# Moving the gating multiply of the attention's output from VectorE to ScalarE and GpSimd, on one core of Trainium2

## The chip, the cores and the metric

The kernel runs on one core of one Trainium2 chip. The metric is the device time of one execution in microseconds (us), lower is better. TensorE is called PE here, VectorE DVE, ScalarE ACT, GpSimd POOL, and SP is SyncE, which issues most DMAs.

## The reference, cut to what matters

x has 8 sequences of 512 tokens with 128 features, all in float32. A linear attention (no softmax) of 16 heads and a routed feed-forward network with 8 experts both work on the normalised x, and their product is added to x:

```python
xn = layernorm(x)
# attention: q, k normalised per head, scores scaled by beta of the key's head, causal mask
scores = einsum('blhd,bthd->bhlt', l2norm(q), l2norm(k)) * beta * tril
s = einsum('bhlt,bthe->blhe', scores, v).reshape(B, L, D) @ Wo
# experts: eid = argmax(xn @ centroids.T), out = xn + alpha * ffn_of_expert(layernorm(xn))
g = silu(out_of_experts)
x = x + s * g
```

## The kernel before, in words

The 4096 tokens are 32 tiles (NT) of 128 tokens, four (TPS) to a sequence. The kernel has three stages. In the first, x is normalised and projected to q, k, v and beta (proj), and every token's expert is found. In the second, the tokens, sorted by expert through a table in HBM, go through the experts in 39 slots (SLOTS) of 128; the gates g are written back by token with indirect DMAs of GpSimd (L325), and GpSimd makes the first four (KB) outer products of the attention in between. SyncE then loads the gates into the tile row, one DMA per sequence (L269).

The third stage is the attention, with one tile after another. For tile n:

- GpSimd makes kv, the outer products of keys and values (L315), into one of four buffers; that of tile n waits until PE is done with that of tile n-4 (pre_ok).
- PE makes prefix, the causal sums of kv, by a matmul with a triangle, in two halves (L624, waits for kv and for m of tile n-2), between them the transpose of q (L637), and then the state for later tiles (L642, not for the fourth tile of a sequence).
- DVE multiplies prefix by q into m (L949), multiplies the state by a mask (L954, not for the fourth tile), and reduces m to attn (L956).
- PE turns attn into aT_ps and adds the product with the state (turn_output, L610 for the first tile of a sequence, else L612 and L615). ACT copies it to aT (L468), as it copied q's transpose to qT (L464).
- PE multiplies aT by Wo (output_product, L621). All products up to tile 28 go to one PSUM bank (7), those of tiles 29 to 31 to three banks that are free by then.
- DVE multiplies that product by the gates into row (gated_sums, L1001) and GpSimd adds the input into xin (add_input, L335); for the last tile (LAST = 1) DVE adds too (L1004). SyncE writes each finished tile out, in order (L275).

The order on each engine is written out by hand, and waits are counts of semaphores. PE's call attention(n) issues the sums of n, the output product of tile n-4 (LAG = 4) and the turn of tile n-1. The product of tile n waits for u_ok of tile n-1, as the bank has to be empty. DVE's loop gates tile n-4 after the reduce of tile n, and the last four after the loop. GpSimd adds tile n-9 after outer product n. ACT copies qT of n and aT of n-1. w2_sb holds the second weights of the experts, in the shape 128 x 8 x 4 x 128, that is 32 blocks of 128 columns; nothing reads it in the attention.

Of the kernel before, what the change touches and what calls it, by code (L numbers as in the profile page):

```python
# [8 lines left out]
ALU = mybir.AluOpType  # L9
# [4 lines left out]
D = 128  # L14
H, DH = 16, 8
SEQS, SEQ = 8, 512
NT = SEQS * SEQ // P
TPS = SEQ // P
# [13 lines left out]
RN, RALPHA, RSC2, RID, RS = 0, D, D + 1, D + 2, D + 3  # L32
# [10 lines left out]
LAG = 4  # L43
RG = 8
KB = 4
# [1 line left out]
AB = 6  # L47
SEQS_HALF = SEQS // 2

LAST = 1  # L50

GROUPS = (slice(0, TPS), slice(TPS, 3 * TPS), slice(3 * TPS, 6 * TPS), slice(6 * TPS, NT))
PLACED = 3 * TPS
# [2 lines left out]
def build(nc, x, wq, wk, wv, wo, wb, bb, cent, ln_g, ln_b, w1, b1, w2, b2, out):  # L56
# [6 lines left out]
    with ctx:  # L63
        def sb(name, shape, dt=F32):
            return ctx.enter_context(nc.sbuf_tensor(name, shape, dt))

        def sem(name):
            return ctx.enter_context(nc.semaphore(name))

        xin = sb("xin", [P, NT, D])  # L70
        row = sb("row", [P, NT, RS])
# [7 lines left out]
        w2_sb = sb("w2_sb", [P, E, FC, D])  # L79
# [42 lines left out]
        gate = xT[:, NT - RG:, :]  # L122
        logit = sb("logit", [P, NT, H])

        mx = sb("mx", [P, NT])
        mw = sb("mw", [P, PLACED])
        eq = sb("eq", [P, PLACED, E])
# [40 lines left out]
        s_ps = [bank[:, 7, 0:D]] * (NT - LAG + 1) + [bank[:, i, 0:D] for i in (4, 5, 0)]  # L168
# [12 lines left out]
            bv_ok v_ok q_ok tables_ok bias_ps_ok bias_ok scat_in pad_in  # L181
            kv_ok pre_ok m_ok red_ok qT_ps_ok qT_ok st_ps_ok st_ok aT_ps_ok aT_ok s_ps_ok
            xl_ok xlT_ps_ok xlT_ok hT_ps_ok hT_ok xb_ok y_ps_ok z_ok gate_ok
            u_ok o_ok last_ok out_in"""
        S = {n: sem(n) for n in names.split()}
        (w_in, small_in, bb_in, wo_in, ffn_in, iota_ok, const_ok, small_T, small_ok, dv,
         sums_ok, var_ok, rough_ok, ln_ok, xn_ok, xT_ps_ok, xT_ok, aff_ok, pj_ps_ok, pj_ok, sq_ok, sum_ok,
# [1 line left out]
         bv_ok, v_ok, q_ok, tables_ok, bias_ps_ok, bias_ok, scat_in, pad_in,  # L189
         kv_ok, pre_ok, m_ok, red_ok, qT_ps_ok, qT_ok, st_ps_ok, st_ok, aT_ps_ok, aT_ok, s_ps_ok,  # L190
         xl_ok, xlT_ps_ok, xlT_ok, hT_ps_ok, hT_ok, xb_ok, y_ps_ok, z_ok, gate_ok,
         u_ok, o_ok, last_ok, out_in) = S.values()
        x_in = [sem(f"x_in{i}") for i in range(len(GROUPS))]
        w1_in = [sem(f"w1_in{i}") for i in range(WR)]
        rows_in = [sem(f"rows_in{i}") for i in range(RL)]
# [1 line left out]
        gates_in = [sem(f"gates_in{i}") for i in range(SEQS)]  # L197
# [24 lines left out]
        def _(sp):  # L222
# [47 lines left out]
            for n in range(NT):  # L270
                if n < NT - LAST:
                    sp.wait_ge(o_ok, n + 1)
# [6 lines left out]
        def _(pool):  # L279
            g = nc.gpsimd  # L280
# [27 lines left out]
            def outer_product(n):  # L308
                if n % TPS == 0:
                    pool.wait_ge(v_ok, n // TPS + 1)  # L310
                if n >= KB:
                    pool.wait_ge(pre_ok, n - KB + 1)
                k3 = proj[:, n, CK:CK + D].rearrange("p (h d) -> p h d", d=DH)
                v3 = proj[:, n, CV:CV + D].rearrange("p (h e) -> p h e", e=DH)
                g.tensor_tensor(kv[:, n % KB, :].rearrange("p (h e d) -> p h e d", d=DH, h=H),  # L315
                                k3.unsqueeze(2).to_broadcast([P, H, DH, DH]),
                                v3.unsqueeze(3).to_broadcast([P, H, DH, DH]), ALU.mult).then_inc(kv_ok, 1)
# [10 lines left out]
            for s in range(SLOTS):  # L328
                write(s)
                if s >= OUTERS_FROM and s % 3 == 0 and (s - OUTERS_FROM) // 3 < KB:  # L330
                    outer_product((s - OUTERS_FROM) // 3)

            def add_input(n):
                pool.wait_ge(u_ok, n + 1)
                g.tensor_tensor(xin[:, n, :], row[:, n, RN:RN + D], xin[:, n, :], ALU.add).then_inc(o_ok, 1)  # L335
            for n in range(KB, NT):
                outer_product(n)
                if n >= KB + 5:
                    add_input(n - KB - 5)
            for n in range(NT - KB - 5, NT - LAST):  # L340
                add_input(n)

        @block.scalar
        def _(act):
            a = nc.scalar
# [120 lines left out]
            def out_aT(n):  # L466
                act.wait_ge(aT_ps_ok, n + 1)
                a.copy(aT[:, n % AB, :], aT_ps).then_inc(aT_ok, 1)  # L468

            def layernorm_2(s):  # L470
                act.wait_ge(rows_in[s % RL], 16 * (s // RL + 1))
                if s >= XB:
                    act.wait_ge(xlT_ps_ok, s - XB + 1)
                a.activation(xl[:, s % XB, :], rows[:, s % RL, RN:RN + D], ACT.Copy,
                             scale=rows[:, s % RL, RSC2:RSC2 + 1]).then_inc(xl_ok, 1)
# [32 lines left out]
            for n in range(NT):  # L508
                if n % TPS:
                    out_qT(n)  # L510
                if n:
                    out_aT(n - 1)
            out_aT(NT - 1)

        @block.tensor
        def _(pe):
# [100 lines left out]
            def output_product(n):  # L617
                pe.wait_ge(aT_ok, n + 1)
                if n and n < NT - LAG + 1:
                    pe.wait_ge(u_ok, n)  # L620
                t.matmul(s_ps[n], aT[:, n % AB, :], wo_sb[:, :], start=True, stop=True).then_inc(s_ps_ok, 1)  # L621

            def sums(n, half):
# [82 lines left out]
        def _(dve):  # L706
            v = nc.vector
# [287 lines left out]
                    normalise_queries(s - 2 - SEQS)  # L995

            def gated_sums(n):
                if n % TPS == 0:
                    dve.wait_ge(gates_in[n // TPS], 16)
                dve.wait_ge(s_ps_ok, n + 1)  # L1000
                v.tensor_tensor(row[:, n, RN:RN + D], s_ps[n], row[:, n, RN:RN + D], ALU.mult).then_inc(u_ok, 1)  # L1001
                if n >= NT - LAST:
                    dve.wait_ge(u_ok, n + 1)
                    v.tensor_tensor(xin[:, n, :], row[:, n, RN:RN + D], xin[:, n, :], ALU.add).then_inc(last_ok, 1)  # L1004

            for n in range(NT):
                attention(n)
                if n >= LAG:
                    gated_sums(n - LAG)
            for n in range(NT - LAG, NT):  # L1010
                gated_sums(n)


# [20 lines left out]
```

## Time and profile before

| | us |
|---|---|
| median of 3 runs | 251.47 |
| lowest and highest of them | 248.54, 251.61 |
| the profiled execution | 247.39 |
| span of the profiled execution | 245.6 |

The profile shows one execution. Its span goes from the first to the last recorded instruction; some 1.8 us of the execution lie around it. The times in the rows are microseconds from the start of the span. A row of the timeline has the start, the duration, the engine, line, operation, its output <- inputs, and how many instructions are merged in it (an x6 is six in a row); behind it, in brackets, the idle time of the engine before it and what ended that. PEld is the loading of weights on PE, which overlaps its matmuls.

### The profile page before, as it was taken

To read this page: it belongs to the slowest core of one execution; us is meant where nothing else is said; L and a number is where in the kernel's file an instruction comes from. 1 tells how busy PE (TensorE), PEld (TensorE's weight loads), DVE (VectorE), ACT (ScalarE), POOL (GpSimd) and SP (SyncE) were. 2 spreads that over 40 slices of the span, in tenths; PEclk is the share of its full clock that TensorE was granted. 3 is DMA by queue.
4 is the path that set the end of the run, shared out by engine and by line. 5 is a ranking of instruction groups with operands and counts; after the bars stand their busy time and mean duration, and the time that the engine had idled before them with its cause. 6 is when DMAs were issued, how large, how long until landed. Compare 5 with 4: busy or idle time off the path is not lost.

```text
span 245.6 us, 4846 instructions
## 1 busy us (share of the span) xinstructions
PE 222.6 (91%) x1321; PEld 167.7 (68%) x1321; DVE 199.5 (81%) x476; ACT 95.5 (39%) x283; POOL 147.6 (60%) x150
## 2 busy tenths in 40 slices
PE   4979998999289999999999989999999999999972
PEld 4826666559279999999999975455555555565542
DVE  5597871698859999976578885999999999899993
ACT  2244746789765744455444411111112111111110
POOL 3014375777400455654568887987878787788312
PEclk9977959999869999999999999999999999999999
DMA  6796011123736867597776400480010000100101
GB/s 192 200 279 196 12 55 33 56 79 109 225 77 194 229 187 215 156 266 211 206 200 179 123 22 26 137 207 21 23 32 24 21 21 24 32 23 21 33 24 55
DMA packets 29819, 27.18 MB, mean 111 GB/s; under 512 B 3736, under 2 KB 22611, under 8 KB 29792
## 3 DMA queue, kind: packets, MB, share of 16 engines
q1 hardware_dynamic: 26848, 22.37, 33.3%
q0 software_dynamic: 2272, 4.25, 5.1%
q10 hardware_dynamic: 672, 0.23, 0.4%
q8 instruction: 12, 0.20, 0.3%
q14 instruction: 15, 0.12, 0.2%
HBM read 19.96 MB, written 7.34 MB: 111 GB/s over the span
## 4 chain that ended last, share of the span: by engine, by line
PE 62%; DVE 22%; POOL 6%; issue 5%; DMA 2%; ACT 1%; DVEq 0%; SPq 0%; POOLq 0%
PE bank L661 14%; PE bank L670 14%; PE bank L624 12%; DVE m L949 8%; DVE attn L956 7%; POOL expert_rows L305 6%; PE bank L544 5%; PE bank L621 3%; PE bank L521 3%; PE bank L533 2%; PE bank L539 2%; PE bank L653 2%; PE bank L612 2%; DMA expert_rows<-row,pos_i 2%; PE bank L615 1%
## 5 line engine op out<-in xcount | busy, mean ns | idle before, releaser
L315 POOL TENSOR_TENSOR kv<-proj 128x1024 f32<-128x1024 f32 x32 | 62.3, 1955 | 12.1 <-PE bank L624 11.9
L325 POOL DMA_INDIRECT token_gates<-xT,rows x39 | 39.6, 1016 | 40.2 <-ACT xT L488 36.2
L624 PE MATMUL bank<-kv,tri 128*128 128x512 f32 x128 | 62.9, 593 | 0.0
L305 POOL DMA_INDIRECT expert_rows<-row,pos_i x32 | 31.3, 978 | 31.4 <-issue 16.8
L949 DVE TENSOR_TENSOR m<-bank,proj 128x1024 f32<-128x1024 f32 x32 | 39.0, 1220 | 6.0 <-PE bank L624 5.7
L670 PE MATMUL bank<-w_sb,hT 128*128 x312 | 41.6, 276 | 1.2 <-DVE z L979 1.0
L661 PE MATMUL bank<-xlT,w1s 128*128 128x128 f32 x312 | 41.2, 275 | 0.0
L670 PEld LDWEIGHTS bank<-w_sb,hT 128*128 128x128 f32 x312 | 37.9, 192 | 2.0 <-issue 2.0
L956 DVE TENSOR_REDUCE attn<-m 128x128 f32<-128x1024 f32 x32 | 38.7, 1210 | 0.3
L970 DVE TENSOR_TENSOR hT<-bank,nb_sb 128x512 f32<-128x512 f32 x39 | 26.9, 690 | 14.5 <-PE bank L661 13.0
L661 PEld LDWEIGHTS bank<-xlT,w1s 128*128 128x128 f32 x312 | 38.0, 192 | 0.3 <-ACT xlT L481 0.3
L468 ACT COPY aT<-bank 128x128 f32<-128x128 f32 x32 | 8.5, 265 | 59.5 <-PE bank L615 49.5
L481 ACT ACTIVATE xlT<-bank,gb 128x128 f32<-128x128 f32 x39 | 17.8, 457 | 33.1 <-PE bank L653 33.1
L544 PE MATMUL bank<-wcat,xT 128*128 128x400 f32 x64 | 29.1, 609 | 0.0
L624 PEld LDWEIGHTS bank<-kv,tri 128*128 128x128 f32 x128 | 20.0, 191 | 10.7 <-issue 10.7
L544 PEld LDWEIGHTS bank<-wcat,xT 128*128 128x128 f32 x64 | 13.8, 228 | 9.2 <-issue 4.0
L412 ACT COPY proj<-bank 128x400 f32<-128x400 f32 x32 | 15.3, 492 | 12.0 <-PE bank L544 11.8
L335 POOL TENSOR_TENSOR xin<-row,xin 128x128 f32<-128x128 f32 x31 | 13.3, 431 | 10.7 <-DVE row L1001 10.7
L621 PE MATMUL bank<-wo_sb,aT 128*128 128x128 f32 x64 | 13.7, 301 | 6.0 <-DVE row L1001 5.5
L962 DVE SCALAR_TENSOR_TENSOR xb<-b_bc,rows 128x128 f32<-128x128 f32 x39 | 19.1, 490 | 0.0
L621 PEld LDWEIGHTS bank<-wo_sb,aT 128*128 128x128 f32 x64 | 9.4, 189 | 13.7 <-issue 13.7
L521 PE MATMUL bank<-ident 128*128 128x128 f32 x52 | 9.7, 363 | 8.2 <-DMA expert_rows<-row,pos_i 5.1
(139 smaller groups left out, 312.1 us busy)
## 6 DMA issues: line engine op xcount, KB each, us to landing
w1s<-in_L_ffn_w SPq DMA_DIRECT2D x39, 256.0 KB, 3.2
rows<-expert_rows SPq DMA_DIRECT2D x39, 65.5 KB, 2.8
row<-token_gates SPq DMA_DIRECT2D x8, 256.0 KB, 5.1
out_dram<-xin SPq DMA_DIRECT2D x32, 64.0 KB, 1.5
xin<-in_L_attn_x SPq DMA_DIRECT2D x2, 512.0 KB, 6.8
xin<-in_L_attn_x SPq DMA_DIRECT2D x1, 768.0 KB, 8.0
token_gates<-xT,rows POOLq DMA_INDIRECT x39, 3.4
expert_rows<-pad_rows SPq DMA_DIRECT2D x8, 65.5 KB, 2.0
```

Of the source, the lines that this page charges most:

```text
L305: g.indirect_dma_start(table[:, :], bass.IndirectOffsetOnAxis(ap=pos_i[:, n:n + 1], axis=0), row[:, n, :], None).then_inc(scat_in, 16)
L315: g.tensor_tensor(kv[:, n % KB, :].rearrange("p (h e d) -> p h e d", d=DH, h=H), k3.unsqueeze(2).to_broadcast([P, H, DH, DH]), v3.unsqueez ...
L325: g.indirect_dma_start(gates[:, :], bass.IndirectOffsetOnAxis(ap=rows[:, s % RL, RID:RID + 1].bitcast(I32), axis=0), gate[:, s % RG, :], N ...
L544: t.matmul(bank[:, n % 4, 0:PW], xT[:, n, :], wcat[:, :], start=True, stop=True).then_inc(pj_ps_ok, 1)
L621: t.matmul(s_ps[n], aT[:, n % AB, :], wo_sb[:, :], start=True, stop=True).then_inc(s_ps_ok, 1)
L624: return t.matmul(prefix[:, n % 2, half * BANK:(half + 1) * BANK], tri[:, :], kv[:, n % KB, half * BANK:(half + 1) * BANK], start=True, st ...
L661: last = t.matmul(hT_ps[s % 4][:, c * P:(c + 1) * P], w1s[s % WR][:, c * P:(c + 1) * P], xlT[:, s % RB, :], start=True, stop=True)
L670: last = t.matmul(y_ps[s % 2], hT[:, s % RB, c, :], w2_sb[:, bass.ds(e, 1), c, :].rearrange("p o d -> p (o d)"), start=(c == 0), stop=(c = ...
L949: v.tensor_tensor(m[:, :].rearrange("p (h e d) -> p h e d", d=DH, h=H), prefix[:, n % 2, :].rearrange("p (h e d) -> p h e d", d=DH, h=H), ...
L956: v.tensor_reduce(attn[:, n % 2, :], m[:, :].rearrange("p (c d) -> p c d", d=DH), AX.X, ALU.add).then_inc(red_ok, 1)
L962: v.scalar_tensor_tensor(xb[:, s % XB, :], b2_bc[:, bass.ds(e, 1), :].rearrange("p o d -> p (o d)"), rows[:, s % RL, RALPHA:RALPHA + 1], r ...
L970: v.tensor_tensor(hT[:, s % RB, :, :], hT_ps[s % 4].rearrange("p (c t) -> p c t", c=FC), nb1_sb[:, bass.ds(e, 1), :].rearrange("p o c -> p ...
```

## The change

ACT gets one more copy per tile, from PSUM into out_sb, a view of w2_sb's memory (out_s), for tiles 0 to 28. GpSimd then does the gating multiply (gate_output) ahead of the outer product and the add behind it, both nine tiles behind. PE's output product waits for ACT's copy (s_ok) in place of DVE's multiply. DVE no longer gates within its loop: it does multiply and add of the last three tiles (LAST = 3), after the loop.

```diff
@@ -47,7 +47,7 @@
 AB = 6
 SEQS_HALF = SEQS // 2
 
-LAST = 1
+LAST = 3
 
 GROUPS = (slice(0, TPS), slice(TPS, 3 * TPS), slice(3 * TPS, 6 * TPS), slice(6 * TPS, NT))
 PLACED = 3 * TPS
...
@@ -122,6 +122,8 @@
         gate = xT[:, NT - RG:, :]
         logit = sb("logit", [P, NT, H])
 
+        out_sb = w2_sb[:, :, :, :].rearrange("p e c d -> p (e c) d")
+
         mx = sb("mx", [P, NT])
         mw = sb("mw", [P, PLACED])
         eq = sb("eq", [P, PLACED, E])
...
@@ -330,14 +332,24 @@
                 if s >= OUTERS_FROM and s % 3 == 0 and (s - OUTERS_FROM) // 3 < KB:
                     outer_product((s - OUTERS_FROM) // 3)
 
+            def gate_output(n):
+                if n % TPS == 0:
+                    pool.wait_ge(gates_in[n // TPS], 16)
+                pool.wait_ge(s_ok, n + 1)
+                g.tensor_tensor(row[:, n, RN:RN + D], out_sb[:, n, :], row[:, n, RN:RN + D], ALU.mult).then_inc(u_ok, 1)
+
             def add_input(n):
                 pool.wait_ge(u_ok, n + 1)
                 g.tensor_tensor(xin[:, n, :], row[:, n, RN:RN + D], xin[:, n, :], ALU.add).then_inc(o_ok, 1)
+            behind = KB + LAG + 1
             for n in range(KB, NT):
+                if n >= behind:
+                    gate_output(n - behind)
                 outer_product(n)
-                if n >= KB + 5:
-                    add_input(n - KB - 5)
-            for n in range(NT - KB - 5, NT - LAST):
+                if n >= behind:
+                    add_input(n - behind)
+            for n in range(NT - behind, NT - LAST):
+                gate_output(n)
                 add_input(n)
 
         @block.scalar
...
@@ -467,6 +479,10 @@
                 act.wait_ge(aT_ps_ok, n + 1)
                 a.copy(aT[:, n % AB, :], aT_ps).then_inc(aT_ok, 1)
 
+            def out_s(n):
+                act.wait_ge(s_ps_ok, n + 1)
+                a.copy(out_sb[:, n, :], s_ps[n]).then_inc(s_ok, 1)
+
             def layernorm_2(s):
                 act.wait_ge(rows_in[s % RL], 16 * (s // RL + 1))
                 if s >= XB:
...
@@ -510,6 +526,10 @@
                     out_qT(n)
                 if n:
                     out_aT(n - 1)
+                if n >= LAG:
+                    out_s(n - LAG)
+            for n in range(NT - LAG, NT - LAST):
+                out_s(n)
             out_aT(NT - 1)
 
         @block.tensor
...
@@ -617,7 +637,7 @@
             def output_product(n):
                 pe.wait_ge(aT_ok, n + 1)
                 if n and n < NT - LAG + 1:
-                    pe.wait_ge(u_ok, n)
+                    pe.wait_ge(s_ok, n)
                 t.matmul(s_ps[n], aT[:, n % AB, :], wo_sb[:, :], start=True, stop=True).then_inc(s_ps_ok, 1)
 
             def sums(n, half):
...
@@ -995,19 +1015,15 @@
                     normalise_queries(s - 2 - SEQS)
 
             def gated_sums(n):
-                if n % TPS == 0:
-                    dve.wait_ge(gates_in[n // TPS], 16)
+                dve.wait_ge(gates_in[SEQS - 1], 16)
                 dve.wait_ge(s_ps_ok, n + 1)
-                v.tensor_tensor(row[:, n, RN:RN + D], s_ps[n], row[:, n, RN:RN + D], ALU.mult).then_inc(u_ok, 1)
-                if n >= NT - LAST:
-                    dve.wait_ge(u_ok, n + 1)
-                    v.tensor_tensor(xin[:, n, :], row[:, n, RN:RN + D], xin[:, n, :], ALU.add).then_inc(last_ok, 1)
+                v.tensor_tensor(row[:, n, RN:RN + D], s_ps[n], row[:, n, RN:RN + D], ALU.mult).then_inc(v_u_ok, 1)
+                dve.wait_ge(v_u_ok, n - (NT - LAST) + 1)
+                v.tensor_tensor(xin[:, n, :], row[:, n, RN:RN + D], xin[:, n, :], ALU.add).then_inc(last_ok, 1)
 
             for n in range(NT):
                 attention(n)
-                if n >= LAG:
-                    gated_sums(n - LAG)
-            for n in range(NT - LAG, NT):
+            for n in range(NT - LAST, NT):
                 gated_sums(n)
```

The parts left out name the two new semaphores, s_ok and v_u_ok.

## Rows read from the trace of the kernel before

**Rows 1.** Busy time by stretch: PE, PEld, DVE, ACT, POOL busy; clock, DMA share, GB/s.
```profile
180.00:200.00 20.00, 19.26 (x83) 11.21 (x81) 18.57 (x27) 3.18 (x12) 16.40 (x14) 1.00 0.08 24
```

**Rows 2.** The waits of the attention: total us, times, longest.
```profile
POOL kv L315 <- PE bank L624: 11.9, 18, 1.0
```

**Rows 3.** The chain of waits, end of the attention's loop: start, us, what.
```profile
228.68 0.21 DVE row L1001
...
229.03 0.46 PE bank L621 x2
229.49 0.22 PE bank L612 x2
...
229.93 0.86 PE bank L624 x2
...
231.87 1.22 DVE m L949
```

**Rows 4.** Timeline of tiles 1 to 5, VectorE and one row of PE.
```profile
152.97 1.23 DVE L949 TENSOR_TENSOR m<-bank,proj 128x1024 f32<-128x1024 f32 x1
...
154.31 1.21 DVE L956 TENSOR_REDUCE attn<-m 128x128 f32<-128x1024 f32 x1
...
155.55 1.22 DVE L949 TENSOR_TENSOR m<-bank,proj 128x1024 f32<-128x1024 f32 x1
...
155.57 0.49 PE L612 MATMUL bank<-ident,attn 128*128 128x128 f32 x2 [0.19 <-DVE attn L956]
...
158.22 1.22 DVE L949 TENSOR_TENSOR m<-bank,proj 128x1024 f32<-128x1024 f32 x1
...
160.79 1.23 DVE L949 TENSOR_TENSOR m<-bank,proj 128x1024 f32<-128x1024 f32 x1
...
163.45 1.21 DVE L949 TENSOR_TENSOR m<-bank,proj 128x1024 f32<-128x1024 f32 x1
```

**Rows 5.** Timeline of GpSimd, and the durations of its adds (min/median/max ns).
```profile
163.39 1.95 POOL L315 TENSOR_TENSOR kv<-proj 128x1024 f32<-128x1024 f32 x1 [0.71 <-PE bank L624]
...
174.82 1.95 POOL L315 TENSOR_TENSOR kv<-proj 128x1024 f32<-128x1024 f32 x1 [0.61 <-PE bank L624]
176.73 0.45 POOL L335 TENSOR_TENSOR xin<-row,xin 128x128 f32<-128x128 f32 x1
177.22 1.95 POOL L315 TENSOR_TENSOR kv<-proj 128x1024 f32<-128x1024 f32 x1
...
L335 POOL TENSOR_TENSOR xin<-row,xin x31: 407/415/457, 165.3 to 242.1; 128x128 f32<-128x128 f32 x31
```

**Rows 6.** Groups of the attention by line: ScalarE's copy.
```profile
L468 ACT COPY aT<-bank 128x128 f32<-128x128 f32 x32 | 8.5, 265 | 59.5 <-PE bank L615 49.5 <-PE bank L610 10.1
```

**Rows 7.** Timeline of the end.
```profile
237.61 1.22 DVE L949 TENSOR_TENSOR m<-bank,proj 128x1024 f32<-128x1024 f32 x1 [0.34 <-PE bank L624]
...
238.86 1.22 DVE L956 TENSOR_REDUCE attn<-m 128x128 f32<-128x1024 f32 x1
...
241.06 0.30 PEld L612 LDWEIGHTS bank<-ident,attn 128*128 128x128 f32 x2
...
241.37 1.19 POOL L335 TENSOR_TENSOR xin<-row,xin 128x128 f32<-128x128 f32 x3 [0.56 <-DVE row L1001]
...
242.72 0.29 DVE L1001 TENSOR_TENSOR row<-bank,row 128x128 f32<-128x128 f32 x1 [1.04 <-PE bank L621]
243.05 0.29 DVE L1004 TENSOR_TENSOR xin<-row,xin 128x128 f32<-128x128 f32 x1
```

**Rows 8.** The output DMAs' issues (min/median/max ns).
```profile
L275 SPq DMA_DIRECT2D out_dram<-xin x10: 332/332/536, 228.5 to 243.4; - x10
```

**Rows 9.** Timeline of GpSimd and VectorE in the experts; L962's durations.
```profile
144.83 1.98 POOL L315 TENSOR_TENSOR kv<-proj 128x1024 f32<-128x1024 f32 x1
...
145.31 1.66 DVE L962 SCALAR_TENSOR_TENSOR xb<-b_bc,rows 128x128 f32<-128x128 f32 x1
...
L962 DVE SCALAR_TENSOR_TENSOR xb<-b_bc,rows x39: 332/343/1934, 74.2 to 145.3; 128x128 f32<-128x128 f32 x39
```

More of the change, by code:

```diff
@@ L183, in build @@
             xl_ok xlT_ps_ok xlT_ok hT_ps_ok hT_ok xb_ok y_ps_ok z_ok gate_ok
-            u_ok o_ok last_ok out_in"""
+            s_ok u_ok o_ok v_u_ok last_ok out_in"""
         S = {n: sem(n) for n in names.split()}
@@ L191, in build @@
          xl_ok, xlT_ps_ok, xlT_ok, hT_ps_ok, hT_ok, xb_ok, y_ps_ok, z_ok, gate_ok,
-         u_ok, o_ok, last_ok, out_in) = S.values()
+         s_ok, u_ok, o_ok, v_u_ok, last_ok, out_in) = S.values()
         x_in = [sem(f"x_in{i}") for i in range(len(GROUPS))]
```

## The prediction

> **What bounds the kernel now.** The stage that the change touches is the attention, from 148 us to the end at 245.6. I read it in this order: the busy time by stretch, the waits, the chain of waits, then single tiles in the timeline. In [rows 1] PE and VectorE are both busy for over 90% of a stretch of the stage and ScalarE for 16%, and GpSimd has 3.6 us of 20 left over. So nothing there says yet which engine sets the pace: two nearly full engines may hand the work to and fro. The waits say that GpSimd isn't it: it waits 11.9 us in all for the prefix sums of PE [rows 2].
>
> The chain shows the handing over, and here the reader should follow one turn [rows 3]. VectorE's reduce of tile 27 ends at 228.68. Then come the gating multiply (L1001, 0.21 of it beyond the reduce), 0.14 us until PE sees it, the output product L621 (0.46), the turn of the attention output (L612, L615), the prefix sums L624, and at 231.87 the multiply m of tile 29. So 3.19 us pass from the end of one tile's reduce to m of the tile after next; the tile between (28) runs beside this on VectorE. The output product is in this turn for one reason: all outputs share bank 7, so L621 of tile n-4 waits for u_ok, the multiply that empties the bank, and VectorE does this multiply only after its reduce. Tile 5 starts its m at 163.45 and tile 29 at 231.87 [rows 3, 4]: 68.42 us for 24 tiles, 2.851 us a tile. The turn agrees with that: 3.19 plus the 2.55 from m to the end of its reduce (152.97 to 154.31 + 1.21 = 155.52, [rows 4]) is 5.74 for two tiles, 2.87 each.
>
> **The change, part by part.**
>
> *The multiply leaves VectorE and L621 leaves the turn.* ScalarE now empties bank 7. The trace of before has this case in it: during tiles 0 to 3 nothing is gated yet and there's no output product. There the reduce of tile 1 ends at 155.52, PE starts the turn at 155.57, and m of tile 3 starts at 158.22 [rows 4]: 2.70 us where a gated tile takes 3.19. So the two-tile turn becomes 2.70 + 2.55 = 5.25, or 2.62 a tile. VectorE alone (m, state product, reduce) needs 2.58 where the tile has a state product (152.97 to the next m at 155.55, [rows 4]) and an estimated 2.51 in the fourth tile, which has none: 2.56 on the mean. PE alone: eight halves of the sums at 0.86, thirteen pairs of products at 0.22 (4 of L621, 3 of L612, 3 of L615, 3 of L642) and four single transposes at half a pair, 10.2 us for four tiles, 2.55 each. Letting each m start at the later of its two conditions, over four tiles, I get 10.42 us, 2.605 a tile. The measured 152.97 to 160.79 for three tiles, 2.607, says the same, without L621. L621's own 0.22 now lies in the time in which PE waits for the reduce. In one tile of four PE's own work is 2.71 and not under the 2.6; the 10.42 has that in it (it costs 0.06 there, caught up in the next).
> From m of tile 5, which neither kernel starts later (before it only one multiply stands), to m of tile 31 are 26 tiles: 163.45 + 26 x 2.605 = 231.2, where it was 237.61 [rows 7]. **6.4 us gone.** Bounds of the pitch: 2.56 (VectorE alone) gives 7.6, 2.62 gives 6.0.
>
> *ScalarE's copies.* Twenty-nine more of 0.265 us [rows 6] on an engine that is busy for 16%. The place in its order matters more. The copy of output n-4 stands behind that of aT n-1, which PE makes ready some 0.8 us after the reduce; so bank 7 is free 1.35 us after the reduce, and PE asks for it 2.5 us after. It stands ahead of the next copy of qT, which is ready after 1.7 us. Both are met, so I take nothing. If the copy were late, L621 would go behind the reduce again: a rival below. From the other side nothing can be gained here beyond the pitch above.
>
> *GpSimd's multiplies.* The trace doesn't show this operation on GpSimd; nearest is its add of the same shape, 0.407 to 0.457 us [rows 5]. A pass with one outer product and one add takes 2.40 us where nothing is awaited (174.82 to 177.22). With the multiply it is 2.40 plus 0.37 (three adds in a row took 1.19 us, so one more costs (1.19 - 0.45) / 2, [rows 7]) to 0.50 (0.457 and the 0.04 gap between instructions): 2.77 to 2.90. I take 2.83. That is more than PE's new pitch of 2.605, so GpSimd falls behind by 0.22 a tile; it starts with a lead. Outer product 9 starts at 163.39 [rows 5] in both kernels, and 31 then at 163.39 + 22 x 2.83 = 225.65, done at 227.6. PE wants it for the sums of tile 31, which begin 1.94 us ahead of that tile's m (229.93 against 231.87, [rows 3]), at 229.24. So 1.6 us of the lead are left, and the cost is nothing. The cover is gone above (229.24 - 165.34) / 22 = 2.90 us a pass; each 0.1 beyond costs 2.2 us. The multiply's wait for ScalarE's copy stands ahead of the outer product, with the adds and the output DMAs behind it; the copy of tile n-9 is done 1.2 us before PE frees the buffer that the outer product wants, so it isn't what GpSimd waits for.
> The Trainium skill (GPSIMD Engine Reference, Engine selection) would keep an elementwise multiply on VectorE, since GpSimd is about half as fast with two inputs. The trace agrees in kind (0.41 to 0.46 against VectorE's 0.28 to 0.29), and it is the other engine's spare time that decides here.
>
> *The tail.* Before, the last reduce ends at 238.86 + 1.22 = 240.08 and the last add at 243.05 + 0.29 = 243.34 [rows 7], 3.26 us later: the multiply of tile 27, three output products, and only at 241.06 the turn of tile 31. Now those products are done before the reduce ends, and the turn starts 0.05 after it, as at 155.57. From the turn to VectorE's last multiply stay 242.72 - 241.06 = 1.66, then 0.33 to the add and 0.29 for it: 2.33 us. **0.9 us gone.** In its shade VectorE does multiply and add of tiles 29 and 30: at 0.33 and 0.20 us a step they end 1.1 us after the reduce, 0.6 before the last multiply can start. GpSimd has six pairs left at 228.0, about 1 us each with the wait between multiply and add: four done at 232, the last two follow ScalarE's copies and end at about 234.5. The last DMA is issued after the add at 236.0; those of tiles 28 to 30 need 0.33 to 0.54 us each from 234.5 [rows 8], so they are just out of its way.
> One thing speaks against the split. VectorE's L962 has both inputs in SBUF. Four times it met a GpSimd outer product, and then took up to 1.93 us for 0.34; the one at 145.31 ended at 146.97, 0.16 after GpSimd's [rows 9]. VectorE's adds (L1004) are of that kind, now three for one; the first two can meet a GpSimd instruction of 0.45 and end some 0.6 later, which just fits in the 0.6 of slack. The loop's VectorE operations all have one input in PSUM or only one, and the rows before show them at 1.22 beside busy GpSimd.
> The Trainium skill states that as a rule (SBUF — State Buffer, "two separate sides"): a VectorE op with two SBUF inputs and a GpSimd op that reads SBUF exclude each other for the whole instruction. The trace agrees.
>
> **Sum.** 6.4 + 0.9 = 7.3 us. The profiled execution took 247.39 us with a span of 245.6; it becomes 240.1, with a span of 238.3. The median shown is 251.47, 4.1 above that execution; the runs lie 3 us apart. I take the difference off the median: 251.47 - 7.3 = 244.1 us.
>
> **The rivals.**
> - *GpSimd binds a little.* Its pass takes 3.0 us, because the multiply, a gap or the semaphore costs 0.2 more than its neighbours. PE then waits for the outer products of the last tiles: 0.1 x 22 = 2.2 us back, 246.3. For it: the cover is only 0.07 us a pass. Against: the adds never take above 0.457.
> - *GpSimd binds outright, and it gets slower.* From 2.90 + 7.3 / 22 = 3.23 us a pass on, all is lost; at 3.4 (a multiply of 1.0 us, as if it had to wait for VectorE's instructions) the last outer product ends 11 us late: 255.2. Against: VectorE's operations of the loop don't slow the outer products (1.95 us in every row of [rows 5]), so why the multiply.
> - *The output product stays behind the reduce.* If ScalarE's copy is late, L621 keeps its 0.22 in the turn. Then of the 0.49 only 0.27 goes, 0.135 a tile, 3.5 us in 26 tiles, with the tail 4.4: 247.1. Against: 1.1 us of room by the sum above.
> - *The change does nothing for the pace*, because VectorE, busy for 93%, is the bound: then only about 0.1 a tile goes (L1001 sits almost within the start of the next m), 2.6 and the tail 0.9: 248.0. Against: the turn of 2.70 in tiles 1 to 3.
>
> **How the numbers follow.** Forecast 0.70; GpSimd a little 0.10; GpSimd outright 0.05; product behind the reduce 0.08; no pace 0.07. What a measurement of this kernel can tell is about 2%, 5 us, so faster is below 246.4 us. The forecast and half of the second case are faster, with a part of the third: 0.79; same 0.16; slower 0.05. The range goes from 240.8 (7.6 + 0.9, and runs 2 us better) to 248.0, which takes in the second, fourth and fifth case.
>
> **What would show it.** Starts of m 2.6 us apart from tile 5 on (right), 2.7 or more (wrong); no wait of PE's L621 for the copy; GpSimd never idle for PE after its tenth outer product; PE waiting for kv nowhere, or else the GpSimd rival holds; GpSimd's multiply under 0.5; 2.3 us from the last reduce to the last add. It would be wrong if the first outer products started later, or if a wait of PE for ScalarE appeared.

## The result, and the profile after

| | before | changed |
|---|---|---|
| median (runs) | 251.54 (4) | 241.47 (4) |
| lowest and highest | 248.54, 253.03 | 240.44, 243.50 |
| the profiled execution, and its span | 247.39, 245.6 | 243.50, 241.6 |
| ratio to before | | 0.9715, 95% interval 0.9666 to 0.9764 |

The changed kernel is faster, by 2.9%. The ratio goes by fast executions alone, and of the four of the kernel before only the one of 248.54 is fast (the other three are over 1.5% above its fastest, 247.39), so that the gain is 0.0285 x 248.5 = 7.1 us and not the 10.1 us between the two medians. A first look at the two profiled executions is misleading: their spans are 4.0 us apart, while the ratio says some 7. So the first thing to look for is where the stage begins. The timeline of VectorE, m of tile 0 in the kernel before, then m of tiles 0, 5 and 31 in the changed kernel (start, duration):

```profile
150.38 1.23 DVE L949 TENSOR_TENSOR m<-bank,proj 128x1024 f32<-128x1024 f32 x1 [1.47 <-PE bank L624]
```

```profile
153.69 1.22 DVE L969 TENSOR_TENSOR m<-bank,proj 128x1024 f32<-128x1024 f32 x1 [1.47 <-PE bank L644]
...
166.72 1.23 DVE L969 TENSOR_TENSOR m<-bank,proj 128x1024 f32<-128x1024 f32 x1
```

```profile
234.64 1.23 DVE L969 TENSOR_TENSOR m<-bank,proj 128x1024 f32<-128x1024 f32 x1
```

m of tile 0 starts at 153.69 where it was 150.38 in the profile before, 3.3 us later, in code that the change doesn't touch. (1.9 us of it are there at the first product of the experts, 72.3 before and 74.2 in the changed kernel.) From there the two stages can be laid side by side. From m of tile 0 to the end of the last add the kernel before took 243.34 - 150.38 = 92.96 us, the changed one 239.51 - 153.69 = 85.82: **7.1 us less**. From tile 5 to tile 31 it is 67.92 us, 2.612 a tile, where [rows 4, 7] have 74.16, 2.852.

One turn, in the timeline of the changed kernel, all engines. Its lines have moved: L969 is m, L976 the reduce, L641 the output product, L632 the turn, L644 the sums, L484 ScalarE's new copy, L339 and L343 GpSimd's multiply and add, L1020 and L1022 VectorE's.

```profile
220.28 1.21 DVE L976 TENSOR_REDUCE attn<-m 128x128 f32<-128x1024 f32 x1
...
221.17 0.30 PEld L641 LDWEIGHTS bank<-wo_sb,aT 128*128 128x128 f32 x2
...
221.52 1.22 DVE L969 TENSOR_TENSOR m<-bank,proj 128x1024 f32<-128x1024 f32 x1
...
221.54 0.49 PE L632 MATMUL bank<-ident,attn 128*128 128x128 f32 x2
...
222.45 0.27 ACT L484 COPY w_sb<-bank 128x128 f32<-128x128 f32 x1
...
223.92 0.38 PE L641 MATMUL bank<-wo_sb,aT 128*128 128x128 f32 x2
...
224.19 1.22 DVE L969 TENSOR_TENSOR m<-bank,proj 128x1024 f32<-128x1024 f32 x1
```

This answers to [rows 3]. The reduce ends at 220.28 + 1.21 = 221.49; the output product L641 has been issued ahead of it, at 221.17, and the turn L632 starts at 221.54. m of the tile after next comes at 224.19, 2.70 us after the reduce where it was 3.19. ScalarE's copy at 222.45 is done at 222.72, and the product that waits for it starts its matmul at 223.92. That is the room that the prediction gave it.

The busy time by stretch of the changed kernel (PE, PEld, VectorE, ScalarE, GpSimd; then the clock) answers to [rows 1]:

```profile
180.00:200.00 20.00, 20.00 (x88) 12.13 (x88) 19.32 (x22) 5.06 (x22) 20.00 (x23) 1.00 0.10 28
```

PE has gone from 19.26 to 20.00 of 20 us (a matmul's end is modelled, so this isn't PE at its peak), VectorE from 18.57 to 19.32, though it has one instruction less per tile, and GpSimd from 16.40 to 20.00. Three engines are full or nearly so at once. The waits of the stage (total us, times, longest):

```profile
PE bank L641 <- ACT w_sb L484: 0.6, 1, 0.6
...
POOL kv L317 <- PE bank L644: 0.3, 1, 0.3
```

GpSimd's wait for the sums was 11.9 us in 18 waits [rows 2] and is 0.3 in one. PE waits for ScalarE's copy once, 0.6 us, at 235.90, and that one lies ahead of the last turn. Nowhere does PE wait for kv. GpSimd's rows, which answer to [rows 5]:

```profile
166.69 1.95 POOL L317 TENSOR_TENSOR kv<-proj 128x1024 f32<-128x1024 f32 x1 [0.29 <-PE bank L644]
168.60 0.46 POOL L343 TENSOR_TENSOR xin<-row,xin 128x128 f32<-128x128 f32 x1
169.01 0.46 POOL L339 TENSOR_TENSOR row<-w_sb,row 128x128 f32<-128x128 f32 x1
169.43 1.96 POOL L317 TENSOR_TENSOR kv<-proj 128x1024 f32<-128x1024 f32 x1
...
225.85 1.94 POOL L317 TENSOR_TENSOR kv<-proj 128x1024 f32<-128x1024 f32 x1
```

The multiply (L339) takes 0.46 here and the pass 2.74; over 22 passes it is (225.85 - 166.69) / 22 = 2.69. The end, which answers to [rows 7]:

```profile
235.90 0.91 PE L641 MATMUL bank<-wo_sb,aT 128*128 128x128 f32 x6 [0.61 <-ACT w_sb L484]
235.90 1.22 DVE L976 TENSOR_REDUCE attn<-m 128x128 f32<-128x1024 f32 x1
...
237.17 0.30 PEld L632 LDWEIGHTS bank<-ident,attn 128*128 128x128 f32 x2 [0.56 <-DVE attn L976]
...
237.33 0.45 POOL L343 TENSOR_TENSOR xin<-row,xin 128x128 f32<-128x128 f32 x1
237.35 0.59 DVE L1022 TENSOR_TENSOR xin<-row,xin 128x128 f32<-128x128 f32 x1
...
238.90 0.29 DVE L1020 TENSOR_TENSOR row<-bank,row 128x128 f32<-128x128 f32 x1 [0.44 <-PE bank L641]
239.22 0.29 DVE L1022 TENSOR_TENSOR xin<-row,xin 128x128 f32<-128x128 f32 x1
```

The output products of tiles 28 to 30 (x6, two instructions each) run from 235.90 to 236.81, ahead of the reduce's end at 237.12, and the turn starts at 237.17. From the reduce to the last add's end are 2.39 us, where it was 3.26. The add of tile 29 (237.35) takes 0.59, not 0.29: it meets GpSimd's add at 237.33 and ends at 237.94, 0.16 after it, as L962 did in [rows 9].

### The profile page after: what moved, and what is told of

It is laid out like the page before. It is cut to its first block, busy times and chain, and to the rows that moved or that the text cites. A ratio compares the mean times of both kernels' runs of the same rounds, so it can differ in the third digit from the quotient of the medians.

```text
span 241.6 us, 4878 instructions
## 1 busy us (share of the span) xinstructions
PE 220.9 (91%) x1321; PEld 170.2 (70%) x1321; DVE 195.5 (81%) x449; ACT 100.5 (42%) x312; POOL 157.6 (65%) x177
## 4 chain that ended last, share of the span: by engine, by line
PE 77%; DVE 8%; POOL 6%; issue 4%; DMA 2%; ACT 1%; SPq 0%; DVEq 0%; POOLq 0%; ACTq 0%
PE bank L644 21%; PE bank L681 15%; PE bank L690 14%; POOL expert_rows L307 6%; PE bank L564 5%; PE bank L541 3%; PE bank L632 3%; PE bank L559 3%; PE bank L641 3%; PE bank L553 3%; PE bank L635 2%; PE bank L662 2%; PE bank L673 2%; DMA expert_rows<-row,pos_i 2%; DVE m L969 2%
## 5 line engine op out<-in xcount | busy, mean ns | idle before, releaser
L644 PE MATMUL bank<-kv,tri 128*128 128x512 f32 x128 | 62.9, 593 | 0.0
L969 DVE TENSOR_TENSOR m<-bank,proj 128x1024 f32<-128x1024 f32 x32 | 39.2, 1225 | 3.9 <-PE bank L644 1.5
L976 DVE TENSOR_REDUCE attn<-m 128x128 f32<-128x1024 f32 x32 | 38.7, 1211 | 0.3
L564 PE MATMUL bank<-wcat,xT 128*128 128x400 f32 x64 | 27.8, 587 | 0.0
L644 PEld LDWEIGHTS bank<-kv,tri 128*128 128x128 f32 x128 | 20.0, 191 | 10.7 <-issue 10.7
L541 PE MATMUL bank<-ident 128*128 128x128 f32 x52 | 10.6, 388 | 8.2 <-DMA expert_rows<-row,pos_i 5.1
L662 PEld LDWEIGHTS bank<-proj 128*128 128x128 f32 x48 | 9.1, 190 | 11.5 <-issue 9.1
L490 ACT ACTIVATE xl<-rows 128x128 f32<-128x128 f32 x39 | 15.2, 389 | 1.6 <-DMA rows<-expert_rows 1.6
L541 PEld LDWEIGHTS bank<-ident 128*128 128x128 f32 x52 | 9.9, 293 | 8.4 <-issue 5.2
```

The source lines that it names most:

```text
L541: t.matmul(bank[:, spare, 0:P], ident[:, :], ident[:, :], start=True, stop=True)
L564: t.matmul(bank[:, n % 4, 0:PW], xT[:, n, :], wcat[:, :], start=True, stop=True).then_inc(pj_ps_ok, 1)
L644: return t.matmul(prefix[:, n % 2, half * BANK:(half + 1) * BANK], tri[:, :], kv[:, n % KB, half * BANK:(half + 1) * BANK], start=True, st ...
L969: v.tensor_tensor(m[:, :].rearrange("p (h e d) -> p h e d", d=DH, h=H), prefix[:, n % 2, :].rearrange("p (h e d) -> p h e d", d=DH, h=H), ...
L976: v.tensor_reduce(attn[:, n % 2, :], m[:, :].rearrange("p (c d) -> p c d", d=DH), AX.X, ALU.add).then_inc(red_ok, 1)
```

## The experiments

Each was profiled and timed beside the kernel before. A ratio is to that kernel in the same comparison. Four of the rows (changed again, multiply ahead of the reduce, product late and LAST = 1) share one comparison; the changed kernel is in none of the later ones. "Stage" is from the start of m of tile 0 to the end of VectorE's last add, which takes the part ahead of it out of the comparison; "pace" is m of tile 5 to m of tile 31, divided by 26. It is a mean: where the starts of m are not evenly apart, the text says so.

| kernel | ratio (95% interval) | pace, us | stage, us |
|---|---|---|---|
| before | 1 | 2.852 | 92.96 |
| changed | 0.9715 (0.9666 to 0.9764) | 2.612 | 85.82 |
| changed again | 0.9682 (0.9631 to 0.9732) | 2.613 | 85.83 |
| before again | | 2.852 | 93.26 |
| multiply ahead of the reduce | 0.9857 (0.9778 to 0.9936) | 2.748 | 89.65 |
| product late | 0.9822 (0.9753 to 0.9891) | 2.722 | 89.10 |
| LAST = 1 | 0.9672 (0.9609 to 0.9734) | 2.613 | 86.00 |
| two multiplies | 0.9961 (0.9909 to 1.0014) | 2.770 | 89.93 |
| three multiplies | 1.0391 (1.0275 to 1.0507) | 3.118 | 99.16 |
| multiply from SBUF | 1.0439 (1.0331 to 1.0548) | 3.379 | 105.98 |
| later turn | 0.9682 (0.9617 to 0.9748) | 2.610 | 85.76 |
| later turn, fewer waits | 0.9728 (0.9667 to 0.9788) | 2.597 | 85.38 |

**Is the late start chance?** The changed kernel again:

> The changed kernel once more, with nothing altered. In its first profile the stage from m of tile 0 to the last add took 85.8 us against 93.0 of before, 7.1 us less, though the stage began 3.3 us later. If that late start is chance (first theory), the stage takes 85.8 again, within 0.2, m of tile 0 starts anywhere from 150 to 154 us, and the ratio to before is 0.970 to 0.973. If the late start belongs to the change (second theory), m of tile 0 starts at 153.5 again, and the ratio is 0.983.

and the kernel before again:

> The kernel before once more, with nothing altered. If the part ahead of the attention varies by chance in either kernel, m of tile 0 starts at 152 to 156 us where the first profile of it had 150.38, and from there to the last add it takes 93.0 again, within 0.3. If the change has delayed the attention's start, m of tile 0 starts at 150.4 again.

Neither has an edit. m of tile 0 started at 155.64 in the changed kernel and at 155.16 in the one before. So the start moves by 4.8 us between two executions of the kernel before alone; its first profile caught an early one, while the stage repeats: 85.83 against 85.82, and 93.26 against 92.96 (that 0.3 is all in the tail, the pace is the same to the last digit). The theory that the change delays the start falls, by the ratio above all: it asked for 0.983, and the ratio is 0.9682, with an interval that ends at 0.9732. Two expectations were a little too narrow: the start was to lie between 150 and 154 us, and the ratio between 0.970 and 0.973. What moves the start stays open.

**What made the pace: the product's place, or VectorE's load?** First with VectorE's load kept:

> The kernel before, with VectorE's gating multiply of tile n-4 moved from behind the reduce of tile n to ahead of it. VectorE does all that it did; only PE's output product no longer waits for something that comes after the reduce. First theory (the gain comes from the place of the output product in the turn): the turn is 2.70 and VectorE's part 2.75 with the multiply in it, so 2.72 us a tile from tile 5 to 31 where before has 2.85, and the tail 0.9 shorter: 4 us faster than before, 3 slower than the changed kernel. Second theory (the gain comes from VectorE's lesser load): 2.85 a tile, no change against before beyond the tail's 0.9.

```diff
                 if n % TPS < TPS - 1:
                     dve.wait_ge(st_ps_ok, states_till(n) + 1)
                     v.tensor_tensor(state...)
+                if n >= LAG:
+                    gated_sums(n - LAG)
                 dve.wait_ge(m_ok, n + 1)
                 v.tensor_reduce(attn...)
...
                 attention(n)
-                if n >= LAG:
-                    gated_sums(n - LAG)
```

It is 1.4% faster than before (interval 0.6 to 2.2%) with the same instructions on every engine, and 3.8 us longer in the stage than the changed kernel. The pace, 2.748, is nearer to the first theory's 2.72 than to 2.85. The 0.03 that it missed is seen in its chain of waits (start, us, what):

```profile
201.59 1.23 DVE m L949
202.81 0.20 DVE state L954
203.01 0.20 DVE row L1003
203.21 1.14 DVE attn L958
...
204.37 1.22 DVE m L949
```

The chain now stays on VectorE: m, state product, multiply (L1003, 0.20), reduce, 2.78 from m to m. So the load counts too, as soon as the turn lets it: with the product freed in this way the pace gains 0.10 a tile, and then VectorE with its multiply is the bound. But the multiply has been moved to a dearer place. Ahead of the reduce it costs VectorE its 0.20 in full (2.78 from m to m, where the changed kernel needs 2.58); behind the reduce, where the kernel before has it, it costs 0.08, as the rows of that kernel show wherever m has nothing to wait for (188.91 - 186.25 = 2.66):

```profile
186.25 1.22 DVE L949 TENSOR_TENSOR m<-bank,proj 128x1024 f32<-128x1024 f32 x1 [0.34 <-PE bank L624]
...
188.91 1.21 DVE L949 TENSOR_TENSOR m<-bank,proj 128x1024 f32<-128x1024 f32 x1
```

Then the other way round, with the load gone and the product late:

> The changed kernel, in which PE's output product of tile n-4 also waits for the reduce of tile n-1, as it did in effect before. ScalarE, GpSimd and VectorE do what they do in the changed kernel. First theory (place of the product): the turn gets the product's 0.22 back, 2.92 + 2.55 for two tiles, 2.73 us a tile where the changed kernel has 2.61: 26 x 0.12 = 3.2 us slower than the changed kernel. Second theory (VectorE's load): 2.61 a tile and no difference.

```diff
                 if n >= LAG:
+                    pe.wait_ge(red_ok, n + 1)
                     output_product(n - LAG)
```

The pace is 2.722 (2.73 expected), the stage 3.3 us longer than the changed kernel's, the ratio 1.4% above the 0.9682 of the changed kernel in the same comparison. The turn in its chain of waits:

```profile
201.18 1.14 DVE attn L977
...
202.36 0.49 PE bank L641 x2
202.85 0.22 PE bank L632 x2
```

and m of the tile after next, in the timeline:

```profile
205.23 1.22 DVE L970 TENSOR_TENSOR m<-bank,proj 128x1024 f32<-128x1024 f32 x1 [0.35 <-PE bank L644]
```

The reduce ends at 202.32, the product stands next (L641), ahead of the turn (L632), which in the changed kernel follows the reduce at once. The two experiments go from before to after in both orders. Freeing the product first gives 0.10 us a tile (2.852 to 2.748), and taking the multiply off VectorE then 0.14. Taking the multiply off first gives 0.13 (2.852 to 2.722), and freeing the product then 0.11. It would be wrong to call the one half "the turn" and the other "the load". The 0.13 is the turn's too: the multiply stood in it, ahead of the product, and from a reduce to m of the tile after next there are now 205.23 - 202.32 = 2.91 us where there were 3.19, with m still waiting for PE in every second tile. And the 0.14 holds for a multiply ahead of the reduce. What ties the four kernels together is that the slower of two things sets the pace. One is the turn: its length and the 2.55 from m to the end of the reduce, shared by two tiles, or (3.19 + 2.55) / 2 = 2.87 before, 2.73 with the product late and 2.62 in the changed kernel. The other is VectorE's own work, 2.75 with the multiply ahead of the reduce and 2.58 without it. What the load alone is worth, with the multiply behind the reduce as it was, the kernel with the multiply from SBUF shows below: 0.03 against the changed kernel (whose 2.61 has some waits for PE over VectorE's own 2.58).

**GpSimd's cover.** The multiply doubled:

> The changed kernel, in which GpSimd does each gating multiply a second time, into a place that nothing reads. The profile has 2.69 us for a GpSimd pass and 0.37 for a further multiply, so a pass is 3.06 us. The cover should end at 2.90: in the changed kernel outer product 31 ends at 227.79 and PE begins the sums of tile 31 at 232.54, 4.75 us over 22 passes. First theory: the loop's last tiles wait for GpSimd, m of tile 31 comes 22 x 0.16 = 3.5 us later, and then GpSimd's own tail of six passes of 1.3 us ends last: 5 to 6 us slower than the changed kernel, about as slow as the one before, or 1 us under it. Second theory (GpSimd is off the path whatever it does): no difference.

```diff
+        spare = xT[:, 8:24, :]
...
                 pool.wait_ge(s_ok, n + 1)
+                g.tensor_tensor(spare[:, (2 * n) % 16, :], out_sb[:, n, :], row[:, n, RN:RN + D], ALU.mult)
                 g.tensor_tensor(row[:, n, RN:RN + D], out_sb[:, n, :], ...)
```

and tripled, with a second such line:

> As with two multiplies, but three: a pass is 3.43 us, 0.53 over the cover's 2.90. m of tile 31 comes 22 x 0.53 = 11.7 us after the changed kernel's, and the tail adds 3 to 4: 15 us slower than the changed kernel, 8 slower than the one before. If the price went by the load and not by a threshold, it would be twice that of the second multiply.

The additional products are written and never read. With two, a pass takes 3.08 us, m of tile 31 comes 85.06 us after m of tile 0 instead of 80.95, 4.1 later (3.5 expected), and the span from m of tile 0 to the end is 6.8 us longer (5 to 6 expected); the gain is gone (ratio 0.996). With three, a pass is 3.47, m of tile 31 comes 13.2 us later (11.7 expected), the span is 18.0 us longer (15 expected), and the time is 3.9% above before, 9.8 us (8 expected). The waits of the kernel with two, and its GpSimd at the end:

```profile
PEld bank L646 <- POOL kv L318: 4.1, 10, 0.7
...
PE bank L646 <- POOL kv L318: 2.0, 6, 0.5
```

```profile
232.67 1.94 POOL L318 TENSOR_TENSOR kv<-proj 128x1024 f32<-128x1024 f32 x1
...
242.55 0.45 POOL L345 TENSOR_TENSOR xin<-row,xin 128x128 f32<-128x128 f32 x1
```

and its m of tiles 22 and 23:

```profile
209.23 1.23 DVE L971 TENSOR_TENSOR m<-bank,proj 128x1024 f32<-128x1024 f32 x1
...
212.24 1.23 DVE L971 TENSOR_TENSOR m<-bank,proj 128x1024 f32<-128x1024 f32 x1 [0.46 <-PE bank L646]
```

PE waits for kv, which it doesn't in the changed kernel. Outer product 31 starts at 232.67, and GpSimd's own tail goes on to 243.00, 1.3 us behind VectorE's last add at 241.74. The 2.770 of the table is no steady pace: up to m of tile 21 the starts are 2.61 apart, as in the changed kernel, and from tile 22 on 3.07, which is GpSimd's pass. With three multiplies the lead is used up at tile 15, and from tile 16 on it is 3.48. The first additional multiply of 0.39 a pass costs 4.1 us at m of tile 31, the second (as long) 9.1 more. That is a threshold, not a price for load. Its place is where the sum puts it: (13.2 - 4.1) / 22 = 0.41 for the second, which is a pass's growth of 0.39 in full, and the 4.1 are reached by a pass of 3.08 if the cover ends at 3.08 - 4.1 / 22 = 2.89. The changed kernel has 2.69. Beyond m of tile 31 comes GpSimd's tail, which the prediction left out of its prices: 6.8 - 4.1 = 2.7 us with two multiplies.

**VectorE multiplies from the copy in SBUF.**

> ScalarE empties the bank as in the changed kernel and PE waits for that copy, but VectorE does the gating multiply, behind its reduce as before, from the copy in SBUF (the last tile from PSUM). The output product is out of the turn. First theory (both inputs in SBUF, so VectorE and GpSimd exclude each other): some of the multiplies take 0.5 to 2.1 us where they were 0.28, as they wait for an outer product of 1.95 us, and the pace is 2.75 a tile or worse. Second theory (no exclusion, only the 0.28 at VectorE): 2.65 a tile, 5 us faster than before and 1 to 1.5 slower than the changed kernel.

```diff
-                dve.wait_ge(s_ps_ok, n + 1)
-                v.tensor_tensor(row[...], s_ps[n], row[...], ALU.mult)
+                dve.wait_ge(s_ok, n + 1)
+                v.tensor_tensor(row[...], out_sb[:, n, :], row[...], ALU.mult)
```

with ScalarE's copies and PE's wait as in the changed kernel; the last tile still comes from PSUM. It is 4.4% slower than before. In its timeline GpSimd's outer product and VectorE's multiply, and the multiply's durations (min/median/max ns):

```profile
190.62 1.95 POOL L316 TENSOR_TENSOR kv<-proj 128x1024 f32<-128x1024 f32 x1 [1.35 <-PE bank L633]
191.08 1.63 DVE L1013 TENSOR_TENSOR row<-w_sb,row 128x128 f32<-128x128 f32 x1
...
192.64 1.21 DVE L958 TENSOR_TENSOR m<-bank,proj 128x1024 f32<-128x1024 f32 x1
```

```profile
L1013 DVE TENSOR_TENSOR row<-w_sb,row x31: 277/846/1982, 166.9 to 258.2; 128x128 f32<-128x128 f32 x31
```

The outer product starts at 190.62 and ends at 192.57; the multiply starts at 191.08, inside it, and ends at 192.71: 1.63 us for what takes 0.28 from PSUM. The median is 0.85, the longest 1.98. The pace is 3.38 against an expected "2.75 or worse", so the first theory holds, and its cost is larger than I had thought, since each such multiply also stands ahead of the next m. The end of the same trace has the second theory's case in it. In the last six tiles no multiply meets an outer product for long, and each takes 0.28:

```profile
252.07 0.28 DVE L1013 TENSOR_TENSOR row<-w_sb,row 128x128 f32<-128x128 f32 x1
252.26 1.22 DVE L958 TENSOR_TENSOR m<-bank,proj 128x1024 f32<-128x1024 f32 x1
```

There m starts 2.64 us apart (from tile 25 to 31; 3.60 from 5 to 25), where the second theory had 2.65 and the changed kernel has 2.62 in the same tiles. So the 3.38 is the clash with GpSimd and nothing else of this kernel, and with the product freed by ScalarE's copy VectorE's multiply behind its reduce would cost 0.03 a tile. This is the alternative that the change avoids: with the output in SBUF and GpSimd busy with outer products, the multiply has to leave VectorE.

**The three last tiles on VectorE.**

> The changed kernel with LAST = 1: ScalarE and GpSimd also do tiles 29 and 30. Loop unchanged. In the tail GpSimd has four more instructions behind the add that ends at 237.8, near 0.5 each, so the add of tile 30 ends near 239.7, and the last DMA is issued 0.4 behind that one, at 240.1 and not at 239.5: 0.5 to 0.8 us slower than the changed kernel. If GpSimd's tail were hidden behind the last tile's own chain, no difference; if the add of tile 31 on VectorE meets GpSimd's add, another 0.3.

```diff
-LAST = 3
+LAST = 1
```

The ratio can't tell it from the changed kernel. In the profile, the loop is the same (80.96 us from m of tile 0 to that of tile 31), and the last output DMA is issued at 242.8, 86.3 us after m of tile 0 at 156.49, where the changed kernel issues it at 239.5, 85.8 after. GpSimd and VectorE at its end:

```profile
241.94 0.41 POOL L343 TENSOR_TENSOR xin<-row,xin 128x128 f32<-128x128 f32 x1
242.03 0.46 DVE L1022 TENSOR_TENSOR xin<-row,xin 128x128 f32<-128x128 f32 x1
```

GpSimd's add of tile 30 (241.94) is its last, and VectorE's last add, 0.46 long, has to let it pass. 0.5 us, at the low end of what was expected, and below what the total time shows.

**What bounds the pace now?**

> The changed kernel, in which PE and ScalarE turn each attention output one tile later, so that the prefix sums of the next tile no longer wait for the reduce (q's transposes get three buffers in b2_all's memory, and the reduce waits until PE has read the buffer that it overwrites). Then VectorE alone sets the pace: 2.58, 2.58, 2.58, 2.51, or 2.56 a tile, where the changed kernel has 2.61: 26 x 0.05 = 1.3 us from m of tile 5 to that of tile 31, tail unchanged, so 84.5 us from m of tile 0 to the last add. If PE's own 2.55 a tile and its uneven tiles (2.71 and 2.38) set the pace, 2.60 and nothing gained. The ratio to before can't tell this; the stage in the profile can.

```diff
-        qT = sb("qT", [P, 2, P])
+        qT = b2_all[:, 0:3, :]
...
-                if n >= 1:
-                    turn_output(n - 1)
+                if n >= 2:
+                    turn_output(n - 2)
...
+                if n >= 2:
+                    dve.wait_ge(aT_ps_ok, n - 1)
                 dve.wait_ge(m_ok, n + 1)
                 v.tensor_reduce(attn...)
```

Pace 2.610, stage 85.76: nothing gained (ratio 0.968, as the changed kernel's). My forecast for it missed, and the 2.60 of the other case was met for another reason than it gave. VectorE's rows say why:

```profile
190.32 1.21 DVE L980 TENSOR_REDUCE attn<-m 128x128 f32<-128x1024 f32 x1
191.56 1.23 DVE L971 TENSOR_TENSOR m<-bank,proj 128x1024 f32<-128x1024 f32 x1
192.89 1.22 DVE L980 TENSOR_REDUCE attn<-m 128x128 f32<-128x1024 f32 x1
194.20 1.23 DVE L971 TENSOR_TENSOR m<-bank,proj 128x1024 f32<-128x1024 f32 x1
```

In the tile without a state product, m to reduce is 192.89 - 191.56 = 1.33, where the changed kernel has 1.26: the added wait. And the next m starts 0.09 after the reduce's end (194.11), not 0.03 as at 191.56: it's a sequence's first, and has the wait for the queries more. That makes 2.58, 2.58, 2.58 and 2.64, or 2.60 a tile. One more thing hides in the mean: m of tile 29 starts 2.93 after that of tile 28, 0.35 more than in such a tile elsewhere, though nothing of the kind is in the changed kernel. The wait for the queries was put to the test, the added wait stays:

> The kernel with the later turn, in which VectorE waits for the scaled queries once, at tile 0, and not at each sequence's first tile. In the profile of the later turn m starts 0.03 us after the reduce in three tiles of four and 0.09 after it where this wait stands between, and the added wait for PE's read of attn costs 0.07 in the tile without a state product. First theory (VectorE alone sets the pace there, wait instructions included): 10.44 less 0.06 for four tiles, 2.59 a tile, 0.4 us less in all than the later turn's 85.8 from m of tile 0 to the last add. Second theory (PE's own work or the handing over still sets it): 2.61 again.

```diff
-                if n % TPS == 0:
-                    dve.wait_ge(q_ok, n // TPS + 1)
+                if n == 0:
+                    dve.wait_ge(q_ok, SEQS)
```

Pace 2.597 and stage 85.38, as the first theory had it (2.59, 0.4 us less):

```profile
192.94 1.22 DVE L980 TENSOR_REDUCE attn<-m 128x128 f32<-128x1024 f32 x1
194.19 1.23 DVE L971 TENSOR_TENSOR m<-bank,proj 128x1024 f32<-128x1024 f32 x1
```

```profile
225.19 1.23 DVE L971 TENSOR_TENSOR m<-bank,proj 128x1024 f32<-128x1024 f32 x1
...
226.87 1.22 DVE L980 TENSOR_REDUCE attn<-m 128x128 f32<-128x1024 f32 x1 [0.26 <-issue]
228.13 1.22 DVE L971 TENSOR_TENSOR m<-bank,proj 128x1024 f32<-128x1024 f32 x1
```

The 0.09 is now 0.03, and m starts 0.03 or 0.04 after the reduce in every tile: VectorE never waits for PE there. Its steady pace, tile 5 to 28, is 2.583, where the later turn has 2.598 and the changed kernel 2.610. The rows at 225.19 are tile 28, where the reduce starts 0.34 late and m of tile 29 comes 2.94 after that of tile 28, as in the later turn. The profile names no engine that it waited for, and the cause stays open. In the later turn this takes back the 0.3 us that the tiles before had gained, here half of the 0.6. This version has the shortest stage, 0.4 us under the changed kernel's; its ratio, 0.9728 from two runs, can't tell the two apart. VectorE sets the pace there, waits included; so PE's own work was the smaller of the two and there is little left to gain in this order of work.

## Why the prediction was right, point by point

- *The turn*: 3.19 to 2.70 as forecast, and 2.612 a tile where 2.605 was worked out. Over four tiles the starts of m are 2.62, 2.58, 2.67 and 2.57 apart, 10.44 to 10.45 for 10.42. VectorE's own part was taken a little too small: in the tile without a state product it needs 2.57 and not 2.51, as the gap ahead of a sequence's first m is 0.09 and not 0.03. Of the 0.24 gained, the turn is nearly all; VectorE's load, left where it was, is worth 0.03 by the last tiles of the kernel that multiplies from SBUF.
- *ScalarE's copies cost nothing*: right, with one wait of 0.6 us that lies in the shade of the last reduce. The prediction had named such a wait as a sign of being wrong, and it was too strict in that: the wait came, and cost nothing. Its other sign, a later start of the first outer products, came too (tile 9 at 166.69 and not 163.39 "in both kernels"), but from m of tile 0 it is 13.00 us where it was 13.01.
- *GpSimd's pass*: taken as 2.83, measured 2.69, below the range of 2.77 to 2.90 too. The term was mis-sized by 0.14, because neighbouring instructions start 0.04 ahead of the end of the one before (169.01 in the rows above); the 2.40 of the pass before had a gap of 0.04 in it instead, and I had added another. So the cover had 4.7 us left, not 1.6: 232.54, where the sums of tile 31 begin, less the outer product's end at 227.79. The limit of 2.90 stood: the kernel with two multiplies puts it at 2.89.
- *The tail*: 0.87 us less against 0.9, with the meeting of VectorE's and GpSimd's adds where it was looked for, and its price, 0.30, inside the slack.
- *The sum*: 7.3 us forecast; 7.1 in the stage of the profiles, 7.1 by the ratio. The forecast time of 244.1 was 2.6 too high. The difference was right, and the median that it was taken from was not a firm base: 251.47 came from three runs, and eleven runs of the kernel before in a later comparison have a median of 249.97. Taken off the 248.54 that the ratio goes by, the same difference gives 241.2, where 241.47 was measured.
- *The rivals*: GpSimd as the bound didn't occur, but the experiments show it 0.2 us a pass away. Its price was too low, as it counted the loop and not GpSimd's tail: all was to be lost from 3.23 us a pass on, and at 3.08 the gain is gone. The product behind the reduce is what "product late" has: forecast 2.9 us worse than the change, 3.3 in the stage. That the change does nothing for the pace because VectorE is full is refuted: with its load unchanged the pace falls from 2.852 to 2.748. The core of truth in it is that, once the product is free, VectorE's multiply is the next bound, 0.14 a tile ahead of the reduce and 0.03 behind it. The chances have a slip: "a part of the third" case, GpSimd outright at 255.2, can't be faster, and its whole 0.05 already stands under slower, so that some 0.04 of the 0.79 have no source.

## What to carry to other kernels

When two engines are both over 90% busy, follow one turn of the loop from engine to engine and list what stands in it only because of the order of issue. Here a PSUM bank was emptied behind a reduce, so the next matmul into it stood there as well; a copy on an idle engine took both out, and that was nearly all of the gain. And work out for the engine that takes the work over not its busy share but its lead: how late may its last piece be, divided by the number of passes. Below that limit the load is free. Above it the loop runs as before until the lead is used up and then at the pace of that engine, and the engine's own tail comes on top.

## What the runs showed of the hardware that wasn't expected

- A VectorE multiply with both inputs in SBUF took up to 1.98 us (median 0.85) beside GpSimd's outer products, and 0.28 with one input in PSUM. That is the rule that the prediction takes from the Trainium skill (SBUF — State Buffer, "two separate sides"), and the trace agrees. Unexpected was its price in a loop, 0.77 us a tile against the changed kernel over 26 tiles: the copy to SBUF, harmless by itself, made it.
- The same VectorE multiply cost its engine 0.20 a tile ahead of the reduce and 0.08 behind it (2.78 and 2.66 from m to m, 2.58 without it), though it lasts 0.28 in both.
- A further wait ahead of a VectorE instruction was worth 0.06 to 0.07 us where nothing covered it: 0.03 to 0.09 between reduce and m, and 1.26 to 1.33 between m and reduce in the tile without a state product. With a state product in between, the start of the reduce stayed at 1.34 after m with the added wait or without.
- GpSimd instructions that follow one another without a wait overlap by 0.04 us, so a third short one cost 0.37 to 0.39 and not its 0.41 to 0.46.
